# Two running maxima per graph in place of one, with another order of the steps

## What was changed

`ext` becomes twice as wide and holds two running maxima. ScalarE copies the first tile into one half and the second tile into the other; VectorE folds the eleven others alternately into the halves, each fold behind the one before the last. One reduction takes the maximum over all eight parts of 256. The numbers in all step tables are new, and so is the order that follows from them.

```diff
+FOLDS = [tuple((i,) for i in range(2, NT))] * 2
+COPIES = [(0, 1)] * 2
+N_FOLDS = len(FOLDS[0])
+N_COPIES = sum(map(len, COPIES))
+HALF = GT * N
...
-        ext = [sb(f"ext{i}", [P, GT * N]) for i in range(2)]
-        ext_h = sb("ext_h", [P, 2 * N])
+        ext = [sb(f"ext{i}", [P, 2 * GT * N]) for i in range(2)]
...
-                if some(n := folds_before(s0 - 1)):
-                    pe.wait_ge(folded, n)
-                if some(n := s0 - 1 - folds_before(s0 - 1)):
-                    pe.wait_ge(taken, n)
+                folds, copies = map(max, zip((0, 0), *(read_by(s) for s in (s0 - 3, s0 - 2) if s >= 0)))
+                if some(folds):
+                    pe.wait_ge(folded, folds)
+                if some(copies):
+                    pe.wait_ge(taken, copies)
...
+            def first_slot(q, b, i):
...
+                c, half = main_slot(s), i
                 act.wait_ge(selected, burst_of(s) + 1)
-                copy(ext[b][:], main_ps[:, c:c + 2 * BANK]).then_inc(taken, 1)
+                copy(ext[b][:, half * HALF:(half + 1) * HALF], main_ps[:, c:c + 2 * BANK]).then_inc(taken, 1)
...
-                elif some(n := q(2 * (SLOTS - 1), b * (SLOTS - 1) + i - 1)):
-                    dve.wait_ge(folded, n)
-                dve.wait_ge(selected, burst_of(s) + 1)
-                dve.tensor_tensor(ext[b][:], main_ps[:, c:c + 2 * BANK], ext[b][:], ALU.max).then_inc(folded, 1)
+            def fold(q, b, k):
+                tiles = [stream(q, b, i) for i in FOLDS[b][k]]
+                at = [main_slot(n) for n in tiles]
+                into = ext[b][:, k % 2 * HALF:(k % 2 + 1) * HALF]
+                read = [main_ps[:, c:c + HALF] for c in at] + [into]
+                if k >= 2:
+                    dve.wait_ge(folded, q(2 * N_FOLDS, b * N_FOLDS + k - 1))
...
+                else:
+                    dve.wait_ge(taken, copies_through(q, b, k))
+                dve.wait_ge(selected, burst_of(tiles[-1]) + 1)
+                dve.tensor_tensor(into, read[0], read[1], ALU.max).then_inc(folded, 1)
...
-                    dve.tensor_tensor(ext_h[:], ext[b][:, 0:2 * N], ext[b][:, 2 * N:4 * N], ALU.max
-                                       ).then_inc(halved, 1)
...
-                    dve.tensor_tensor(ext_r[:], ext_h[:, 0:N], ext_h[:, N:2 * N], ALU.max).then_inc(ext_done, 1)
+                dve.tensor_reduce(ext_r[:], ext[b][:].rearrange("p (g n) -> p n g", n=N), AX_X, ALU.max
+                                  ).then_inc(ext_done, 1)
```

More of the change, by code:

```diff
@@ L66 @@
 POOL_STEPS = {
[8 rows of a table removed]
[8 rows of a table added]
 }
 SELECT_STEPS = {
[L77 to L80, removed]
+    ("SELECT", 0, 0): 86.396, ("SELECT", 0, 1): 87.754, ("SELECT", 0, 2): 88.885, ("SELECT", 0, 3): 94.181,
@@ L81 @@
+    ("SELECT", 0, 4): 95.424, ("SELECT", 0, 5): 100.291, ("SELECT", 0, 6): 103.622, ("SELECT", 0, 7): 105.722,
+    ("SELECT", 0, 8): 108.558, ("SELECT", 0, 9): 114.690, ("SELECT", 0, 10): 117.969, ("SELECT", 0, 11): 122.919,
+    ("SELECT", 0, 12): 123.969,
 }
 ACT_STEPS = {
-    ("FIRST", 0, 0): 52.322, ("STD", 0, 0): 60.042, ("FIRST", 1, 0): 73.443, ("STD", 1, 0): 75.640,
-    ("LOG", 0, 0): 79.784, ("SQH", 0, 0): 105.547, ("NEW", 0, 0): 143.559, ("SQO", 0, 0): 194.749,
+    ("STD", 0, 0): 82.277, ("FIRST", 0, 0): 86.650, ("FIRST", 0, 1): 87.877, ("STD", 1, 0): 101.783,
@@ L85 @@
+    ("FIRST", 1, 0): 104.824, ("FIRST", 1, 1): 105.704, ("LOG", 0, 0): 119.398, ("SQH", 0, 0): 139.619,
+    ("NEW", 0, 0): 168.189, ("SQO", 0, 0): 209.538,
 }
 VECTOR_STEPS = {
[L87 to L95, removed]
@@ L96 @@
-    ("VARH", 0, 0): 123.104, ("CENTRE", 0, 0): 180.901, ("CENTRE", 0, 1): 199.076, ("VARO", 0, 0): 211.564,
+    ("TABLE", 0, 1): 56.153, ("TABLE", 0, 2): 61.651, ("TABLE", 0, 3): 66.732, ("TABLE", 0, 4): 70.728,
+    ("TABLE", 1, 1): 76.659, ("TABLE", 1, 2): 82.416, ("TABLE", 1, 3): 83.508, ("TABLE", 1, 4): 84.189,
+    ("FOLD", 0, 0): 84.492, ("FOLD", 0, 1): 90.686, ("FOLD", 0, 2): 92.105, ("FOLD", 0, 3): 92.716,
+    ("FOLD", 0, 4): 93.420, ("FOLD", 0, 5): 93.468, ("FOLD", 0, 6): 94.338, ("FOLD", 0, 7): 95.583,
@@ new lines @@
+    ("FOLD", 0, 8): 96.136, ("FOLD", 0, 9): 101.133, ("FOLD", 0, 10): 102.332, ("EXT", 0, 0): 103.292,
+    ("FOLD", 1, 0): 104.496, ("FOLD", 1, 1): 108.549, ("FOLD", 1, 2): 110.780, ("FOLD", 1, 3): 111.018,
+    ("FOLD", 1, 4): 112.068, ("FOLD", 1, 5): 115.296, ("FOLD", 1, 6): 116.808, ("FOLD", 1, 7): 118.090,
+    ("FOLD", 1, 8): 121.453, ("FOLD", 1, 9): 122.275, ("FOLD", 1, 10): 122.946, ("EXT", 1, 0): 123.746,
+    ("VARH", 0, 0): 138.858, ("CENTRE", 0, 0): 202.577, ("CENTRE", 0, 1): 203.894, ("VARO", 0, 0): 221.366,
@@ L97 @@
 }
 GPSIMD_STEPS = {
[L99 to L103, removed]
@@ L104 @@
-    ("YO", 0, 0): 163.745, ("ROOTO", 0, 0): 196.228, ("OUT", 0, 0): 204.645,
+    ("NARROW", 0, 0): 29.425, ("STAT", 0, 0): 63.392, ("NARROW", 1, 0): 67.376, ("STAT", 0, 1): 69.459,
+    ("STAT", 1, 0): 82.933, ("STAT", 1, 1): 87.270, ("RATT", 0, 0): 104.591, ("AMP", 0, 0): 116.567,
+    ("ATT", 0, 0): 121.521, ("YPART", 0, 0): 127.934, ("YH", 0, 0): 130.549, ("ROOTH", 0, 0): 135.512,
+    ("H", 0, 0): 135.561, ("M2R", 0, 0): 140.438, ("M2R", 0, 1): 140.822, ("RH", 0, 0): 149.924,
+    ("NARG", 0, 0): 151.824, ("PLUS", 0, 0): 154.879, ("MINUS", 0, 0): 170.614, ("ZPART", 0, 0): 173.749,
@@ L105 @@
+    ("YO", 0, 0): 178.958, ("ROOTO", 0, 0): 217.781, ("OUT", 0, 0): 224.064,
 }
 SYNC_STEPS = {
-    ("LOAD_X", 0, 0): 50.551, ("LOAD_ADJ", 0, 0): 52.325, ("LOAD_X", 1, 0): 56.584, ("LOAD_ADJ", 1, 0): 61.717,
-    ("STORE", 0, 0): 281.099,
+    ("LOAD_ADJ", 0, 0): 0.042, ("LOAD_ADJ", 1, 0): 7.433, ("LOAD_X", 0, 0): 70.375, ("LOAD_X", 1, 0): 73.384,
+    ("STORE", 0, 0): 284.640,
 }
@@ L179, in main_slot, with fold_of, copies_through, read_by @@
     return s % 3 * 2 * BANK
-def folds_before(s):
-    return s - (s + SLOTS - 1) // SLOTS
+FOLDS = [tuple((i,) for i in range(2, NT))] * 2
[3 more added lines that the diff above has]
+HALF = GT * N
+def fold_of(b, i):
+    return next(k for k, tiles in enumerate(FOLDS[b]) if i in tiles)
+def copies_through(q, b, n):
+    return q(N_COPIES, sum(map(len, COPIES[:b])) + n + 1)
+def read_by(s):
+    j, r = divmod(s, 2 * SLOTS)
+    b, i = divmod(r, SLOTS)
+    if i in COPIES[b]:
+        return 0, copies_through(Pair(j), b, COPIES[b].index(i))
+    return Pair(j)(2 * N_FOLDS, b * N_FOLDS + fold_of(b, i) + 1), 0
 def burst_of(s):
@@ L320, in build @@
         folded = sem("folded")
-        halved = sem("halved")
         ext_done = sem("ext_done")
@@ L704, in onehots @@
                 act.activation(onehot[d][:, 0:n], pool_ps[:, c:c + n], ACT.Relu, bias=mbias[:]).then_inc(emptied, 1)
-            def first_slot(q, b):
+            def first_slot(q, b, i):
                 if some(n := q(2, b - 1)):
-                    act.wait_ge(halved, n)
-                s = stream(q, b, 0)
-                c = main_slot(s)
+                    act.wait_ge(ext_done, n)
+                s = stream(q, b, i)
+                c, half = main_slot(s), i
                 act.wait_ge(selected, burst_of(s) + 1)
-                copy(ext[b][:], main_ps[:, c:c + 2 * BANK]).then_inc(taken, 1)
+                copy(ext[b][:, half * HALF:(half + 1) * HALF], main_ps[:, c:c + 2 * BANK]).then_inc(taken, 1)
             def post_out(q, b, k, c):
@@ L791, in pair @@
                     elif name == "FIRST":
-                        first_slot(q, b)
+                        first_slot(q, b, t)
                     elif name == "LOG":
@@ L848, in _ @@
         def _(dve):
[L849 to L854, removed]
-                elif some(n := q(2 * (SLOTS - 1), b * (SLOTS - 1) + i - 1)):
-                    dve.wait_ge(folded, n)
-                dve.wait_ge(selected, burst_of(s) + 1)
-                dve.tensor_tensor(ext[b][:], main_ps[:, c:c + 2 * BANK], ext[b][:], ALU.max).then_inc(folded, 1)
+            def fold(q, b, k):
[5 more added lines that the diff above has]
+                    dve.wait_ge(folded, q(2 * N_FOLDS, b * N_FOLDS + k - 1))
+                elif len(tiles) == 2:
+                    if some(n := q(2, b - 1)):
+                        dve.wait_ge(ext_done, n)
+                else:
+                    dve.wait_ge(taken, copies_through(q, b, k))
+                dve.wait_ge(selected, burst_of(tiles[-1]) + 1)
+                dve.tensor_tensor(into, read[0], read[1], ALU.max).then_inc(folded, 1)
             def double(q, b, i):
@@ L870, in double, with extrema @@
                 dve.tensor_tensor(table[b][:, :, n:2 * n], table[b][:, :, 0:n], v, ALU.max).then_inc(tabled, 1)
[L872 to L877, removed]
-                    dve.tensor_tensor(ext_h[:], ext[b][:, 0:2 * N], ext[b][:, 2 * N:4 * N], ALU.max
-                                       ).then_inc(halved, 1)
[L880 to L883, removed]
-                    dve.tensor_tensor(ext_r[:], ext_h[:, 0:N], ext_h[:, N:2 * N], ALU.max).then_inc(ext_done, 1)
+            def extrema(q, b):
```

(9 more changed lines are left out.)

## The computation

```python
h_mod = jnp.einsum('bnme,ed->bnmd', h_cat, W_pre) + b_pre
mask = (adj > 0)[..., None]
mx = jnp.max(jnp.where(mask, h_mod, -NEG_BIG), axis=2)
mn = jnp.min(jnp.where(mask, h_mod, NEG_BIG), axis=2)
m = jnp.concatenate([mean, mx, mn, std], axis=-1)
```

## Baseline

| what | value |
|---|---|
| time, median of 3 runs | 712.49 us (712.02 to 712.8) |
| the profiled execution: its time | 707.14 us |
| the profiled execution: its span | 705.2 us |
| matmuls (PE) busy | 623.3 us, 88% |
| VectorE (DVE) busy | 595.4 us, 84% |
| ScalarE (ACT) busy | 474.8 us, 67% |
| GpSimd (POOL) busy | 371.8 us, 53% |
| ScalarE's copy of a first tile | 32 x 1030 ns |
| chain that ended last | PE 66%, DVE 22%, ACT 5% |

### Its profile

How to read it: one execution, slowest core, us unless ns; L and a number is a source line. 1 busy time by engine, 2 the same in 40 slices (tenths; PEclk the granted TensorE clock), 3 DMA queues, 4 the chain that set the end, 5 groups by cost and what they waited for, 6 DMA issues and landing times.

```text
span 705.2 us, 16569 instructions
## 1 busy us (share of the span) xinstructions
PE 623.3 (88%) x5831; PEld 433.9 (62%) x5831; DVE 595.4 (84%) x687; ACT 474.8 (67%) x944; POOL 371.8 (53%) x676
## 2 busy tenths in 40 slices
PE   4888999999999999999999999999999999998841
PEld 3566666667666666766666676666666666665520
DVE  5889899889898998989899898989988898989700
ACT  2664668777776877777676867777686777867411
POOL 3242536465465556645565665546465654645454
PEclk9999999999999999999999999999999999999956
DMA  3100000000100001010100000010010101000001
GB/s 92 39 21 20 17 4 20 20 20 21 27 20 19 9 21 28 20 27 21 27 2 20 27 21 27 20 29 19 1 27 21 27 21 27 1 9 2 8 0 22
DMA packets 22345, 14.61 MB, mean 21 GB/s; under 512 B 11768, under 2 KB 22138, under 8 KB 22266
## 3 DMA queue, kind: packets, MB, share of 16 engines
q1 hardware_dynamic: 20902, 13.26, 7.0%
q10 hardware_dynamic: 1364, 0.30, 0.2%
HBM read 11.46 MB, written 2.10 MB: 19 GB/s over the span
## 4 chain that ended last, share of the span: by engine, by line
PE 66%; DVE 22%; ACT 5%; issue 4%; POOL 2%; ACTq 1%; DVEq 0%; POOLq 0%
PE main_ps L499 25%; DVE ext L858 21%; PE pool_ps L478 6%; PE pool_ps L490 5%; PE pool_ps L588 4%; PE pool_ps L539 4%; PE pool_ps L574 4%; PE pool_ps L448 3%; PE pool_ps L541 3%; PE pool_ps L540 3%; PE pool_ps L554 2%; PE pool_ps L561 2%; PE pool_ps L468 1%; ACT onehot L704 1%; PE pool_ps L548 1%
## 5 line engine op out<-in xcount | busy, mean ns | idle before, releaser
L858 DVE TENSOR_TENSOR ext<-main_ps,ext 128x1024 f32<-128x1024 f32 x384 | 469.9, 1224 | 62.0 <-PE main_ps L499 50.0
L499 PE MATMUL main_ps<-onehot,tab_t 32*128 32x256 f32 x3328 | 243.6, 403 | 15.4 <-DVE ext L858 11.4
L499 PEld LDWEIGHTS main_ps<-onehot,tab_t 32*128 32x128 f32 x3328 | 149.6, 184 | 79.3 <-DVE ext L858 42.4
L704 ACT ACTIVATE onehot<-pool_ps,mbias 128x512 f32<-128x512 f32 (+1 forms) x224 | 143.1, 654 | 37.2 <-PE pool_ps L490 36.9
L478 PE MATMUL pool_ps<-ident,table 128*128 128x128 f32 x416 | 72.7, 288 | 20.8 <-ACT n_parts L747 10.9
L490 PE MATMUL pool_ps<-adjt_all,match 128*128 128x256 bf16 x448 | 83.5, 279 | 8.5 <-ACT onehot L704 3.9
L655 ACT ACTIVATE tab_t<-pool_ps 128x512 f32<-128x512 f32 (+1 forms) x128 | 65.8, 521 | 35.2 <-PE pool_ps L478 35.1
L478 PEld LDWEIGHTS pool_ps<-ident,table 128*128 128x128 f32 x416 | 46.2, 141 | 54.7 <-ACT onehot L704 19.0
L870 DVE TENSOR_TENSOR table<-table,c_val 128x104 f32<-128x104 f32 (+3 forms) x128 | 75.0, 586 | 5.2 <-ACT c_val L655 4.5
L490 PEld LDWEIGHTS pool_ps<-adjt_all,match 128*128 128x128 bf16 x448 | 30.2, 98 | 50.1 <-issue 20.7
L1133 POOL TENSOR_TENSOR r_h<-n_parts,rz 128x256 f32<-128x256 f32 x16 | 11.8, 739 | 83.9 <-ACT n_parts L747 83.9
(11 more groups left out here) (131 smaller groups left out, 995.5 us busy)
## 6 DMA issues: line engine op xcount, KB each, us to landing
adj_f<-in_adj_tr SPq DMA_DIRECT2D x32, 256.0 KB, 3.0
x_t<-in_x_tr SPq DMA_DIRECT2D x32, 64.0 KB, 2.1
out<-y_out SPq DMA_DIRECT2D x16, 128.0 KB, 2.9
match<-in_match SPq DMA_DIRECT2D x1, 448.0 KB, 4.5
w_ext<-in_w_post ACTq DMA_DIRECT2D x2, 48.0 KB
w_ms<-in_w_post ACTq DMA_DIRECT2D x2, 48.0 KB
ident<-in_ident SPq DMA_DIRECT2D x1, 64.0 KB
w_sum<-in_w_post ACTq DMA_DIRECT2D x1, 48.0 KB
```

Of the source, the lines that this page charges most:

```text
L499: return pe.matmul(main_ps[:, at:at + N], tab_t[b][rows, i * P:(i + 1) * P], onehot[i // 2][rows, t * N:(t + 1) * N], start=True, stop=True)
L704: act.activation(onehot[d][:, 0:n], pool_ps[:, c:c + n], ACT.Relu, bias=mbias[:]).then_inc(emptied, 1)
L858: dve.tensor_tensor(ext[b][:], main_ps[:, c:c + 2 * BANK], ext[b][:], ALU.max).then_inc(folded, 1)
```

## Forecast, written ahead of the run

Matmuls and VectorE were taken to wait in turns, with folds in a row setting the pace. A gain of 1.25 us per pair over 16 pairs, 20 us, with nothing from fill and drain, gave 692 us, range 675 to 709 us.

## Timing with the edit

The kernel now needs 0.59% more time.

The changed kernel takes 715.5 us (median of 20 runs, 710.03 to 722.0) against 708.5 us before (20 runs, 706.13 to 712.8); the ratio is 1.0059 with an interval of 1.0036 to 1.0083, so by the ratio it is slower by some 4 us, by the medians by 7 us. The change's runs lie in two groups, nine at 710.0 to 711.4 us and ten at 715.2 to 718.3 us (one more took 722.0 us), and the median and the profiled run, 715.22 us with a span of 713.0 us, fall into the upper one. The forecast of 692 us was counted from the 712.5 us of three early runs; 20 us off the 708.5 us of all twenty would be 688.5 us.

A forecast was written before the change was run, and what follows sets the result against it.

The forecast's parts named there:

- VectorE's busy sum would stay: VectorE, per pair: two folds (2.45 us) and two halvings (2.21 us) go, two reductions (4.56 us) come; sum unchanged within 0.1 us.
- an estimate of 2.28 us for the reduction: Reduction over 2,048 elements on VectorE: from 0.414 us for 256 elements, at about 1.04 ns per further element, 2.28 us each.
- The adverse case that the prediction named: Strided reduction at half the estimated rate adds 4.56 us of VectorE per pair: about 728 us; chance of slower 0.15.
- two accumulators would gain 2 to 2.8 us of VectorE per pair: VectorE folds: unchaining turns 1.27 us into about 1.14 us, saving 0.13 us on most of 22 folds per pair.
- 1.25 us would reach the time: Steady pair: 1.25 us gained of at most 2.4 us, as ScalarE takes two more copies and the long reduction blocks folds.
- Eight folds in 10.18 us: VectorE row before the change: 1.27 us per fold, read as each fold waiting for the one before.
- at most 2.4 us of a pair could be had: Steady pair of 40.6 us: matmuls remain at 38.2 us, so the gain cannot exceed 2.4 us.
- fill and drain would give nothing: Start and end of the kernel: no gain was counted there.

## Afterwards

### Why the prediction was wrong

The main cause of the outcome is the price of the one reduction that joins the eight parts at the end. It takes 3.72 us for each graph where the two halvings took 1.1 us, because the elements that it joins lie 256 apart. With the same reduction over neighbouring elements, which joins the wrong ones and serves for timing alone, and nothing else changed, it took 2.28 us and the kernel 681.4 us; with three maxima over contiguous halves in its place, which join the right parts, 687.5 us; as changed, it is 715.5 us against 708.5 us before. So the distance between the elements cost 34 us, more than everything else in the change gained, and the three maxima would have saved 28 us of it.

- That VectorE's busy sum would stay, by an estimate of 2.28 us for the reduction: this is the step that failed. The estimate was worked out from a reduction that reads neighbours, and holds to the second digit for one that does (2.282 us measured); across the stride it was 3.72 us, and VectorE's busy time per steady pair rose from 36.4 to 38.1 us. The adverse case that the prediction named was this one, with the reduction at half the estimated rate and 728 us; it ran at 0.61 of it.
- That two accumulators would gain 2 to 2.8 us of VectorE per pair, of which 1.25 us would reach the time: this failed as well. The size of one step was right, since two folds take 2.35 us unchained and 2.48 us chained. But the folds mostly stand in twos, so that the 0.13 us is saved on about every second one: with the chaining put back the folds were busy 10.3 us longer over the 16 pairs, and the short gaps between them grew by some 9 us, together about 1.2 us per pair. And nothing of it reached the time. With the chaining put back, the kernel took 715.2 us (unchained 715.5 us), and a pair at full clock 40.3 us either way; with the short reduction it took 680.6 us (unchained 681.4 us). The forecast read as a row of folds alone what is a loop of folds and matmuls: a burst of 1.15 us fills two of three slots, the first of the two folds (1.22 us) empties the slot that the next burst needs, and that burst begins. With the gaps between them the loop took 2.56 us unchained and 2.57 us chained. The second fold runs beside the next burst, and two folds fit into 2.57 us either way. Where bursts stood 2.68 and 3.08 us apart, TensorE's other matmuls or a wait for ScalarE (0.59 us) set the distance, and the folds had still more room. Eight folds in 10.18 us, the row on which the forecast rested, were four rounds of this loop (2.55 us each), which hardly differs from the pace of chained folds. The bursts of the kernel before in that row:

```profile
351.40 1.15 PE L499 MATMUL main_ps<-onehot,tab_t 32*128 32x256 f32 x16 [0.20 <-DVE ext L858]
353.96 1.15 PE L499 MATMUL main_ps<-onehot,tab_t 32*128 32x256 f32 x16
356.53 1.15 PE L499 MATMUL main_ps<-onehot,tab_t 32*128 32x256 f32 x16
```

- That at most 2.4 us of a pair could be had, since matmuls cover 38.2 of 40.6 us, and that 1.25 us would: with the short reduction a pair takes 38.74 us, 1.83 us less than before, so the bound was sound and the gain was there to be had, though not from the chaining. That this kernel's 681.4 us lie within the forecast range is therefore luck. What brings the gain was isolated only in part: with the old order of the steps, two steps placed by hand, and the short reduction the kernel took 716.5 us (707.15 us before on that chip), so in that old order there is no gain. What the new order would do for the old folds was not tried, so the share of the fewer folds is open.
- That fill and drain would give nothing: in the profiled run the eight steady pairs got 0.2 us shorter each and the whole span 7.8 us longer, so all of the loss arose at the ends. From the start of the last joining of the parts to the end it was 40.0 us and became 46.0 us; 2.4 us of that is the reduction, on which all that follows waits. At the other end, in the 30 us from 40 us on, 202 matmuls ran instead of 257 at a granted clock of 0.83 instead of 1.00, and the first pair behind the first reduction took 43.0 us where it had taken 37.6 us. In the run with the chaining put back the clock stayed at 1.00 there, and with the same long reduction that pair took 39.3 us, which suggests that most of this loss went with the clock.

In short: 20 us faster was forecast for a gain that was not in the chaining; a larger one, 27 to 31 us against the kernel before on the same chip, was there with the new order and a short reduction, and the reduction across the stride took it all and 4 to 7 us more.

### What to carry to other kernels

Size a reduction by a row that reads with the same distance between its elements; joining parts by maxima over contiguous halves, although that is three instructions, was 28 us faster in this kernel than one instruction across a stride. Before counting a shorter instruction as a gain, find the loop that it is in: a row of back-to-back folds can be a loop of one fold and one matmul burst, in which the second fold is hidden. And a new order of steps and a change of their durations do not add up: here the same 1.44 us on each reduction cost 1.63 us of a pair in one order and 0.99 us in the other.

### What the runs showed of the hardware

VectorE read 2,048 float32 elements for 256 maxima in 2.28 us when each maximum's eight elements were neighbours and in 3.72 us when they lay 256 elements (1 KB) apart, 1.63 times as long. The Trainium skill, "Advanced Engine Details and Errata", section "SBUF Cachelines", says that accesses which each go to another 16-byte line are penalised, and gives no size for it; these two times agree with it, but do not test the 16 bytes.

TensorE's clock took part in the spread. In the changed kernel the bursts at 40.93, 43.22 and 47.43 us had each waited, 0.6 to 1.8 us, for slots to be emptied, and then the granted clock fell:

```profile
20.00:40.00 20.00, 18.03 (x177) 12.55 (x177) 16.78 (x27) 13.34 (x27) 7.74 (x17) 1.00 0.22 70
40.00:50.00 10.00, 6.55 (x67) 4.29 (x65) 9.97 (x8) 5.26 (x9) 1.59 (x5) 0.91 0.01 2
50.00:60.00 10.00, 8.20 (x60) 5.54 (x62) 6.60 (x7) 6.61 (x13) 4.23 (x7) 0.67 0.01 2
```

It goes from 1.00 (2.4 GHz) to 0.67, a mix of both levels (2.4 and 1.2 GHz); in that stretch a burst took 2.09 us (at 52.49) or 1.15 us (at 56.00). The mean granted clock of the changed kernel was 0.966 to 0.970 in its runs of 710.0 to 711.4 us and 0.955 to 0.964 in those of 715.2 to 718.3 us. What a dip costs shows in the run with the chaining put back: a steady pair took 41.7 to 41.9 us at a granted clock of 0.96, and 40.3 to 40.6 us at 1.00.
